# The last group of the last batch in two halves of its queries, and every table of places new

## The chip, the cores and the metric

The kernel runs on one core of a Trainium2 chip. What counts is the device time of one launch, in microseconds. Five engines work through five separate streams of instructions, each strictly in the order in which it is written, and meet only at semaphores: TensorE (PE), VectorE (DVE), ScalarE (ACT), GpSimd (POOL) and SyncE (SP), which issues nearly all DMAs. An engine that stands at a wait holds back everything behind it.

## What is computed

```python
x = _layernorm(x + attention(x, Wq, Wk, Wv, Wo))          # x: 8 x 512 x 512, f32
x = _layernorm(x + int8_ffn(x, weight, bias))

def attention(x, Wq, Wk, Wv, Wo):       # 16 query heads of 32, 4 key heads
    scores = einsum('bhqd,bhkd->bhqk', q, k) / sqrt(32)
    return einsum('bhqk,bhkd->bhqd', softmax(scores), v) reshaped @ Wo

def int8_ffn(x, weight, bias):          # rows of x and of weight rounded to int8
    acc = einsum('bnd,od->bno', x_q, w_q)
    return acc * x_scale * w_scale + bias
```

## The kernel before

There are eight batches of 512 tokens. In one batch the sixteen query heads are worked off in four **groups** (i) of four heads (j), the keys in four tiles (kt) of 128. One head against one key tile is a **unit**; a batch has 64, and a group 16. `segment` on each engine walks the 64 units, and the tables `FIRST`, `MIDDLE` and `LAST` (batch 0, batches 1 to 6, batch 7) and the tuples below them say in which unit an engine does each other piece. So a number in a table is a place in a queue, not a time. One batch's segment also carries the front of the next batch (transposes, projections K, V, Q) and the tail of the batch before (output projection, first layer norm, int8 product, second layer norm).

For unit u PE multiplies keys by queries into `s_bank` (L457, for a group ahead; DVE takes row maxima, L1030) and again, transposed and with the maximum subtracted, into `st_bank` (`scores_t`, L494). ACT takes the exponentials of it into `probs` (L825), 128 keys by 512 queries at once. PE multiplies these by V (`pv`, L513, into `o_bank`), once for four heads. POOL adds the exponentials of the key tiles up (L1238, `prob_sum`), and PE sums that over the keys by ones (`sums`, L548, into `z_bank`). Then comes the **division** of a group, each step waiting for the one before: ACT Ln and Exp (L831, L833), DVE `correct` (L1057), `scale_o` (L1064, takes `o_bank`), `normalize` (L1069), then the **split** into two parts: ACT `o_split_hi` (L860) and DVE `o_split_lo` (L1075). The output projection (`out_proj`, all passes on L400) takes a token tile t of 128 rows and three passes for each group.

In the last batch the first three groups' passes are done early, as filler (`last_pieces`); group 3 waits for its division, which covers all 512 queries. Its own `pv` and sums are `LAST_PV` and `last_sums`. After unit 63 the four token tiles go through `last_tail`: DVE statistics (L1085, L1087), POOL inverse deviation `inv_std` (L1250 to L1255, the power on L1253), ACT `normalize1` (L867), DVE `scale_of_x` (L1099 to L1105), ACT `round_x` (L877), PE `xq_transpose` (L623), ACT `xq_evacuate` (L889), PE `ffn` (L637), DVE `rescale` (L1111), `residual2` (L1120) and statistics, POOL `inv_std`, ACT `normalize2` (L895), and SP stores the tile (L1365). In `last_tail` the order is the same four times over: on PE transpose and int8 product of tile 0, then of tile 1, and so on.

Of the kernel before, what the change touches and what calls it, by code (L numbers as in the profile page):

```python
# [5 lines left out]
F32 = mybir.dt.float32  # L6
# [39 lines left out]
FIRST_V_PE = (1, 3, 4)  # L46
FIRST_AT = dict(v_act=3, vt_pe=5, vt_act=6, max_pe=0, max_act=0, max_dve=0, stack_act=3, q2_act=1, q2_dve=1)
# [6 lines left out]
PV_AT = (15, 15, 21, 23, 28, 28, 39, 39, 47, 50, 54, 55, 62, 62, 72, 72)  # L54
# [34 lines left out]
FIRST = dict(
    front_pe={Q3: (7, 8), 0: (10,), 1: (11,), 2: (11,), 3: (11,), K: (15, 16, 18, 20), Q0: (24, 26), V: (30, 32), VT: (38,), Q1: (41, 43, 44), Q2: (48, 52)},  # L90
    front_act={Q3: 7, 0: 10, 1: 10, 2: 10, 3: 12, K: 19, Q0: 27, V: 34, VT: 37, Q1: 45, Q2: 52},
    front_dve={Q3: 9, 0: 10, 1: 11, 2: 15, 3: 15, K: 21, Q0: 28, Q1: 46, Q2: 52},
    sums_pe=(19, 22, 36, 52),
    inv_act=(13, 22, 38, 53),
    correct_dve=(6, 23, 39, 53),
    scale_dve=(3, 25, 41, 57),
    norm_dve=(13, 27, 42, 60),
    max_pe=(12, 27, 43, 59),
    max_hi_act=(14, 26, 42, 59),
    max_lo_dve=(14, 27, 44, 60),  # L100
    o_hi_act=(10, 27, 48, 61),
    o_lo_dve=(9, 30, 50, 62),
    load_x_sp=(0, 3, 7, 8))
# [1340 lines left out]
```

## Time and profile before

| | us |
|---|---|
| median of 3 runs | 766.16 |
| lowest, highest | 765.07, 769.26 |
| the profiled execution | 765.29 |
| its span, first to last instruction | 763.4 |
| batch 0, from its first unit | 88.2 (26.4 to 114.6) |
| a middle batch | 88.8 to 89.4 |
| last batch, units 0 to 47 | 60.2 (648.9 to 709.1) |
| from unit 48 to the last output projection | 31.8 (709.1 to 740.9) |
| after it | 22.5 (740.9 to 763.4) |

A batch is bounded by the starts of PE's first L494 of it. The clock that the throttle granted was full speed up to 743.0 us and half of it from there to the end. The wait tables name who released an engine; a wait of PE is lost time only where PE has nothing behind it that could fill it, which in a strict queue is everywhere.

### The profile page before, as it was taken

The page shows a single profiled execution, that of the slowest core. Times are in us where ns is not written, and L with a number is a line of the kernel's source. Part 1 is how long each engine was busy: PE and PEld are TensorE (multiplying, and loading weights), DVE is VectorE, ACT ScalarE, POOL GpSimd, SP SyncE. Part 2 cuts the span into 40 slices and gives each one's busy share as a digit, 9 for nine tenths or more (in the row PEclk, how much of TensorE's full clock was granted, in tenths as well). Part 3 has the DMA queues.
Part 4 walks back from the last instruction along what each step waited for, and adds up shares of the span by engine and source line. Part 5 has one row for each costly group of instructions (what it writes and reads, how often), then busy time and mean ns, then how long its engine had stood idle before and what let it go on. Part 6 is the DMA issues. An engine that isn't in the chain of part 4 may idle for free.

```text
span 763.4 us, 12353 instructions
## 1 busy us (share of the span) xinstructions
PE 730.5 (96%) x3725; PEld 429.9 (56%) x3725; DVE 601.8 (79%) x1075; ACT 480.7 (63%) x881; POOL 585.3 (77%) x686
## 2 busy tenths in 40 slices
PE   8989999999999999999999999999999999999984
PEld 7655646665456655666366654666456663645341
DVE  4878868779887798778987798878987789878356
ACT  4356766657666676656776576666766567658634
POOL 6479868579987799687995799877986869865725
PEclk9999999999999999999999999999999999999995
DMA  7452133133323333143241333233331432121201
GB/s 225 123 164 68 36 81 111 49 92 87 110 71 84 91 86 104 56 104 85 77 126 48 93 87 109 72 86 92 80 107 54 105 85 76 33 61 53 81 27 56
DMA packets 56577, 65.58 MB, mean 86 GB/s; under 512 B 25664, under 2 KB 27712, under 8 KB 56512
## 3 DMA queue, kind: packets, MB, share of 16 engines
q1 hardware_dynamic: 55664, 62.68, 29.7%
q0 software_dynamic: 784, 2.10, 1.1%
q8 instruction: 31, 0.51, 0.3%
q14 instruction: 34, 0.28, 0.1%
q10 hardware_dynamic: 64, 0.02, 0.0%
HBM read 20.71 MB, written 8.39 MB: 38 GB/s over the span
## 4 chain that ended last, share of the span: by engine, by line
PE 52%; SPq 11%; POOL 11%; DVE 8%; issue 8%; ACT 5%; DMA 2%; POOLq 2%; DVEq 0%; ACTq 0%
SPq L367 10%; PE s_bank L457 9%; PE oz_bank L513 9%; POOL prob_sum L1238 8%; PE st_bank L494 8%; PE tail_bank L400 8%; PE front_bank L400 7%; DVE row_max L1030 4%; PE oz_bank L548 4%; ACT probs L825 2%; DMA xq_sb<-round_sb 2%; PE front_bank L407 2%; PE tail_bank L637 1%; POOLq L1254 1%; POOL x_tok L1266 1%
## 5 line engine op out<-in xcount | busy, mean ns | idle before, releaser
L825 ACT ACTIVATE probs<-st_bank 128x512 f32<-128x512 f32 x512 | 293.1, 595 | 157.8 <-PE st_bank L494 155.4
L1030 DVE TENSOR_REDUCE row_max<-s_bank 128x1 f32<-128x512 f32 x496 | 327.4, 681 | 65.2 <-PE s_bank L457 63.8
L1238 POOL TENSOR_TENSOR prob_sum<-prob_sum,probs 128x512 f32<-128x512 f32 x236 | 296.3, 1284 | 0.0
L457 PE MATMUL s_bank<-k_stack,q_stack 96*128 96x512 f32 x496 | 216.4, 438 | 8.3 <-DVE row_max L1030 7.2
L1238 POOL TENSOR_TENSOR prob_sum<-probs 128x512 f32<-128x512 f32 x128 | 161.4, 1284 | 76.5 <-PE oz_bank L548 39.1
L494 PE MATMUL st_bank<-q_stack,k_stack 98*128 98x512 f32 x512 | 205.2, 403 | 1.7 <-ACT probs L825 1.1
L457 PEld LDWEIGHTS s_bank<-k_stack,q_stack 96*128 96x128 f32 x496 | 93.2, 188 | 120.7 <-issue 51.8
L513 PE MATMUL oz_bank<-probs,v_tok 128*32 128x512 f32 x1024 | 128.4, 601 | 0.9 <-DVE neg_max L1049 0.6
L494 PEld LDWEIGHTS st_bank<-q_stack,k_stack 98*128 98x128 f32 x512 | 96.9, 190 | 24.7 <-ACT probs L825 9.0
L513 PEld LDWEIGHTS oz_bank<-probs,v_tok 128*32 128x32 f32 x1024 | 24.3, 108 | 57.0 <-issue 51.4
L1250 POOL TENSOR_TENSOR rs<-mv,small 128x1 f32<-128x1 f32 x64 | 12.1, 189 | 47.6 <-DVE mv L1087 47.4
L400 PE MATMUL tail_bank<-wo_hi,o_hi 128*128 128x512 f32 x116 | 47.2, 407 | 0.0
L400 PE MATMUL front_bank<-x_hi,wq_hi 128*128 128x512 f32 x116 | 47.1, 406 | 0.0
L400 PE MATMUL tail_bank<-wo_lo,o_hi 128*128 128x512 f32 x116 | 46.2, 398 | 0.0
L400 PE MATMUL front_bank<-x_lo,wq_hi 128*128 128x512 f32 x116 | 45.8, 395 | 0.0
L400 PE MATMUL tail_bank<-wo_hi,o_lo 128*128 128x512 f32 x116 | 45.8, 395 | 0.0
L400 PE MATMUL front_bank<-x_hi,wq_lo 128*128 128x512 f32 x116 | 45.5, 392 | 0.0
L1253 POOL TENSOR_TENSOR rs<-rs,small 128x1 f32<-128x1 f32 x64 | 35.1, 548 | 10.5 <-issue 1.6
L1266 POOL TENSOR_TENSOR x_tok<-x_tok,bias 128x512 f32<-128x512 f32 x28 | 36.0, 1284 | 7.2 <-ACT round_sb L877 7.2
L1082 DVE TENSOR_TENSOR y_sb<-tail_bank,y_sb 128x512 f32<-128x512 f32 x28 | 19.3, 688 | 20.7 <-PE tail_bank L400 19.4
L548 PE MATMUL oz_bank<-prob_sum,ones 128*32 128x512 f32 x248 | 33.0, 603 | 1.7 <-POOL prob_sum L1238 1.7
L770 ACT CAST x_hi<-front_bank 128x512 fp32r<-128x512 f32 x27 | 15.8, 587 | 28.3 <-PE front_bank L407 28.3
(190 smaller groups left out, 998.7 us busy)
## 6 DMA issues: line engine op xcount, KB each, us to landing
q_stack<-q_parts SPq DMA_DIRECT2D x348, 64.0 KB, 2.0
x_tok<-in_L_attn_x SPq DMA_DIRECT2D x36, 256.0 KB, 3.0
y_sb<-in_L_attn_x SPq DMA_DIRECT2D x28, 256.0 KB, 2.7
out<-z_sb SPq DMA_DIRECT2D x28, 256.0 KB, 2.0
k_stack<-k_parts SPq DMA_DIRECT2D x84, 64.0 KB, 2.0
q_stack<-o_lo SPq DMA_DIRECT2D x24, 64.0 KB, 2.0
probs<-in_L_attn_Wq SPq DMA_DIRECT2D x1, 1024.0 KB, 7.1
prob_sum<-in_L_attn_Wo POOLq DMA_DIRECT2D x4, 256.0 KB, 4.5
```

What stands on the lines that cost most here:

```text
L367: eng.dma_start(dst[r * HEAD:(r + 1) * HEAD, j, :].bitcast(F32), part[j * HEAD:(j + 1) * HEAD, :]).then_inc(done, 16)
L400: last = nc.tensor.matmul(dst, left(c), right(c), start=(n == 0), stop=(n == PASSES - 1), skip_group_check=True)
L457: nc.tensor.matmul(s_bank[:, qt % 2, :], q_stack[0:STACK, i, j, qt * P:(qt + 1) * P], k_stack[0:STACK, p, j, :], start=True, stop=True).th ...
L494: nc.tensor.matmul(st_bank[:, j % 2, :], k_stack[0:STACK_M, p, j, kt * P:(kt + 1) * P], q_stack[0:STACK_M, i, j, :], start=True, stop=True ...
L513: last = nc.tensor.matmul(o_bank[rows, :], v_tok[:, p, kt, rows], probs[:, kt, j, :], start=(kt == 0), stop=(kt == QT - 1), skip_group_che ...
L548: last = nc.tensor.matmul(z_bank[j * HEAD:(j + 1) * HEAD, :], ones[:, 0:HEAD], addend[:, j, :], start=(n == 0), stop=(n == len(addends) - ...
L825: nc.scalar.activation(probs[:, kt, j, :], st_bank[:, j % 2, :], ACT.Exp, scale=SCALE).then_inc(exp_done, 1)
L1030: nc.vector.tensor_reduce(row_max[:, i % 2, j * QT + qt:j * QT + qt + 1], s_bank[:, qt % 2, :], AX_X, ALU.max).then_inc(max_done, 1)
L1082: nc.vector.tensor_tensor(w["y"], w["bank"], w["y"], ALU.add).then_inc(y_done, 1)
L1238: nc.gpsimd.tensor_tensor(prob_sum[:, j, :], first, probs[:, kt, j, :], ALU.add).then_inc(sum_done, 1)
L1253: nc.gpsimd.tensor_tensor(rs[:, t, 1:2], rs[:, t, 0:1], small[:, 0:1], ALU.pow)
L1266: nc.gpsimd.tensor_tensor(w["xb"], w["xn"], bias[:], ALU.add).then_inc(xb_done, 1)
```

## The change

Group 3 of the last batch is worked off in two halves of 256 queries: the units 48 to 55 are the first half (h = 0), 56 to 63 the second, and each unit now is a **pair** of heads. PE issues two multiplications of 256 columns instead of one of 512, ACT takes both heads in one instruction (128x2x256), POOL adds pairs of heads, and `pv`, the sums, the division and the split are done once for each half on 256 columns. The second half has banks of its own (`tail_bank` for the sums, a half of `s_bank` for the product with V). Token tiles 0 and 1 need only the first half, tiles 2 and 3 the second as well. The four tiles no longer follow one fixed pattern: `LATE_TILES`, `LATE_WO` and the others give every step of every tile its own place in units 46 to 95. Buffers of tiles 0 and 1 move out of `probs`, which the second half still uses. The bias of tiles 0 and 1 waits for `round_done` instead of `xn_done`. All numbers in `FIRST`, `MIDDLE` and `LAST` are new as well, most by one to three units, and three products with V of group 2 come before unit 48 that came behind it.

```diff
-PV_AT = (15, 15, 21, 23, 28, 28, 39, 39, 47, 50, 54, 55, 62, 62, 72, 72)
+PV_AT = (15, 15, 23, 23, 28, 28, 39, 39, 47, 50, 53, 55, 62, 62, 72, 72)
 MIDDLE = dict(
-    sums_pe=(6, 19, 37, 53),
+    sums_pe=(6, 18, 37, 52),
-    unround_act=(21, 31, 41, 49),
+    unround_act=(19, 31, 43, 48),
-    turn_sp=(24, 33, 42, 47),
+    turn_sp=(21, 30, 42, 49),
-    ffn_pe=(30, 35, 49, 57),
+    ffn_pe=(29, 36, 49, 57),
-    rescale_dve=(31, 35, 49, 59),
+    rescale_dve=(31, 36, 49, 58),
-    rstd2_pool=(37, 42, 56, 63),
+    rstd2_pool=(33, 42, 58, 63),
-    norm2_act=(34, 46, 55, 63))
+    norm2_act=(33, 45, 55, 63))
 LAST = dict(
-    norm_dve=(8, 28, 40, 56),
+    norm_dve=(8, 24, 42, 53),
-    o_hi_act=(8, 27, 43, 57),
+    o_hi_act=(10, 27, 42, 52),
...
-LAST_WO_PE = ((46, 69, 67), (48, 78, 56), (48, 74, 79), (65, 71, 69))
-LAST_SUMS_PE = 63
-LAST_STEPS = dict(res1=2, rstd1=0, norm1=0, maxx=7, round=4, bias=20, xqt=7, xq=6, ffn=9, rescale=12, res2=14, rstd2=30, norm2=32)
-LAST_TILE = 2
-LAST_PV = {12: 57, 13: 59, 14: 59}
+LATE_PV = ((54, 54, 54, 57), (59, 61, 61, 64))
+LAST_PV = {8: 42, 9: 44, 10: 47, 11: 47}
+LATE_ADDS = ((51, 51), (56, 59))
+LATE_SUMS = ((55, 57), (63, 66))
+LATE_WO = ((46, 60, 49, 61), (52, 61, 52, 62), (66, 66, 67, 71), (69, 70, 75, 81))
...
+            z, o = ((z_bank, o_bank), (tail_bank, s_bank[:, 1, :]))[h]
...
+                if halves_of(b, i) == (0, 1):
+                    h, kt, pair = late_unit(u)
+                    for e in range(2):
+                        last = nc.tensor.matmul(st_bank[:, u % 2, e * (S // 2):(e + 1) * (S // 2)],
+                                                k_stack[0:STACK_M, p, 2 * pair + e, kt * P:(kt + 1) * P],
+                                                q_stack[0:STACK_M, i, 2 * pair + e, h * (S // 2):(h + 1) * (S // 2)], start=True, stop=True)
+                    last.then_inc(st_done, 1)
...
+                    nc.scalar.activation(probs[:, kt, 2 * pair:2 * pair + 2, h * (S // 2):(h + 1) * (S // 2)],
+                                         st_bank[:, u % 2, :].rearrange("p (e c) -> p e c", e=2), ACT.Exp, scale=SCALE).then_inc(exp_done, 1)
```

On PE, at the end of the program, before (the last products of tiles 0 to 3 with `wo`, then tile by tile transpose L623 and int8 product L637):

```order
L400 MATMUL tail_bank<-wo_hi,o_hi 128x512 [waits o_lo_done,o_hi_done]
L400 MATMUL tail_bank<-wo_lo,o_hi 128x512
L400 MATMUL tail_bank<-wo_hi,o_lo 128x512
L623 MATMUL st_bank<-ident_half,x_tok 128x128 [waits round_done]
L623 MATMUL st_bank<-ident_half,x_tok 128x128 x3
L637 MATMUL st_bank<-w_int,probs 128x512 [waits xqt_read]
L637 MATMUL st_bank<-w_int,probs 128x512 x3
L623 MATMUL st_bank<-ident_half,x_tok 128x128 [waits round_done]
```

The same place now (L681 transposes, L695 is the int8 product, L624 adds the residual, L416 is `wo`):

```order
L416 MATMUL oz_bank<-wo_hi,o_hi 128x512 [waits o_lo_done,o_hi_done]
L416 MATMUL oz_bank<-wo_lo,o_hi 128x512
L416 MATMUL oz_bank<-wo_hi,o_lo 128x512
L681 MATMUL s_bank<-ident_half,x_tok 128x128 [waits round_done]
L681 MATMUL s_bank<-ident_half,x_tok 128x128 x3
L624 MATMUL oz_bank<-x_tok,ident 128x512 [waits x_tok_in3]
L695 MATMUL s_bank<-w_int,round_sb 128x512 [waits xqt_read]
L695 MATMUL s_bank<-w_int,round_sb 128x512 x3
L416 MATMUL oz_bank<-wo_hi,o_hi 128x512 [waits o_lo_done,o_hi_done]
L416 MATMUL oz_bank<-wo_lo,o_hi 128x512
L416 MATMUL oz_bank<-wo_hi,o_lo 128x512
L681 MATMUL oz_bank<-ident_half,x_tok 128x128 [waits round_done]
```

Tile 1's transpose and int8 product (and tile 0's, a few rows ahead) now stand between the last products with `wo`, not behind them.

On POOL, in each middle batch around the end of group 2, before (L1266 adds the bias, L1250 to L1255 is `inv_std` of tile 2, L1238 adds exponentials):

```order
L1266 TENSOR_TENSOR x_tok<-x_tok,bias 128x512 [waits round_done]
L1250 TENSOR_TENSOR rs<-mv,small 128x1 [waits mv2_done]
L1251 TENSOR_TENSOR rs<-mv,small 128x1
L1253 TENSOR_TENSOR rs<-rs,small 128x1
L1255 TENSOR_TENSOR rs<-rs 128x1
L1238 TENSOR_TENSOR prob_sum<-probs 128x512 [waits exp_done,z_done] x4
```

And now:

```order
L1372 TENSOR_TENSOR x_tok<-x_tok,bias 128x512 [waits round_done]
L1322 TENSOR_TENSOR prob_sum<-probs 128x512 [waits exp_done,z_done] x2
L1356 TENSOR_TENSOR rs<-mv,small 128x1 [waits mv2_done]
L1357 TENSOR_TENSOR rs<-mv,small 128x1
L1359 TENSOR_TENSOR rs<-rs,small 128x1
L1361 TENSOR_TENSOR rs<-rs 128x1
L1322 TENSOR_TENSOR prob_sum<-probs 128x512 [waits exp_done,z_done] x2
```

The inverse deviation of tile 2 moved behind two of the additions of group 3.

On ACT, the end of the program now, from the last exponentials on (L866 exponentials, L891 and L893 Ln and Exp of a division, L921 `o_split_hi`, L928 `normalize1`, L938 `round_x`, L956 `normalize2`); before, all 64 exponentials stood ahead of the division and of every piece of the last batch's tail:

```order
L956 ACTIVATE z_sb<-z_sb,rs 128x512 [waits rs2_done]
L891 ACTIVATE inv_sum<-oz_bank 128x256 [waits z_done,norm_done]
L893 ACTIVATE inv_sum<-inv_sum 128x256 [waits ln_done]
L866 ACTIVATE probs<-st_bank 128x2x256 [waits st_done] x3
L921 CAST o_hi<-oz_bank 128x256 [waits wo_done,norm_done]
L866 ACTIVATE probs<-st_bank 128x2x256 [waits st_done] x2
L956 ACTIVATE z_sb<-z_sb,rs 128x512 [waits rs2_done]
L866 ACTIVATE probs<-st_bank 128x2x256 [waits st_done]
L928 ACTIVATE k_parts<-front_bank,rs 128x512 [waits rs1_done]
L891 ACTIVATE inv_sum<-tail_bank 128x256 [waits z_done,norm_done]
L893 ACTIVATE inv_sum<-inv_sum 128x256 [waits ln_done]
L938 ACTIVATE x_tok<-k_parts,x_scale 128x512 [waits xq_turned,xinv_done]
```

The first half's division now stands among the second half's exponentials, and two `normalize2` of the batch before stand there too.

## Rows read from the trace of the kernel before

**Rows 1.** The page, busy time of each engine.
```profile
PE 730.5 (96%) x3725; PEld 429.9 (56%) x3725; DVE 601.8 (79%) x1075; ACT 480.7 (63%) x881; POOL 585.3 (77%) x686
```

**Rows 2.** Busy time by stretch: stretch, length, engines, granted clock, DMA share, GB/s.
```profile
26.40:114.60 88.20, 82.88 (x416) 49.00 (x417) 67.92 (x117) 55.77 (x109) 61.26 (x50) 1.00 0.34 88
470.60:559.50 88.90, 87.49 (x450) 52.15 (x449) 74.17 (x134) 58.30 (x108) 73.28 (x85) 1.00 0.32 88
648.90:709.10 60.20, 57.75 (x293) 31.58 (x292) 46.14 (x84) 40.78 (x74) 42.78 (x51) 1.00 0.18 52
709.10:740.90 31.80, 31.80 (x171) 14.70 (x169) 14.59 (x27) 15.58 (x27) 12.75 (x22) 1.00 0.18 56
740.90:763.40 22.50, 9.46 (x33) 3.63 (x32) 14.10 (x32) 10.78 (x16) 12.50 (x34) 0.55 0.12 47
```

**Rows 3.** Waits of PE, 114 to 649: total, times, longest.
```profile
PE s_bank L457 <- DVE row_max L1030: 5.5, 15, 0.5
PE tail_bank L637 <- DMA xq_sb<-round_sb: 2.1, 5, 0.7
PE oz_bank L548 <- POOL prob_sum L1238: 1.1, 5, 0.3
```

**Rows 4.** Waits of PE in the last batch, 648 to 741.
```profile
PE st_bank L494 <- ACT probs L825: 1.1, 2, 0.9
PE s_bank L457 <- DVE row_max L1030: 0.6, 2, 0.5
```

**Rows 5.** Timeline (start, length, idle before) of POOL, ACT, SP, a middle batch.
```profile
548.72 0.19 POOL L1255 TENSOR_TENSOR rs<-rs 128x1 f32<-128x1 f32 x1
548.87 5.00 POOL L1238 TENSOR_TENSOR prob_sum<-probs 128x512 f32<-128x512 f32 x4
...
550.08 0.80 ACT L895 ACTIVATE z_sb<-z_sb,rs 128x512 f32<-128x512 f32 x1
...
553.77 0.58 SPq L1365 DMA_DIRECT2D out<-z_sb  x1
```

**Rows 6.** Timeline of PE: one transpose set, then the end of the program.
```profile
134.62 0.60 PE L407 MATMUL front_bank<-ident,x_tok 128*128 128x128 f32 x4
...
730.12 1.04 PE L513 MATMUL oz_bank<-probs,v_tok 128*32 128x512 f32 x8
...
740.28 0.39 PE L400 MATMUL tail_bank<-wo_lo,o_hi 128*128 128x512 f32 x1
740.52 0.40 PE L400 MATMUL tail_bank<-wo_hi,o_lo 128*128 128x512 f32 x1
...
745.33 1.89 PE L637 MATMUL st_bank<-w_int,probs 128*128 128x512 bf16 x4 [0.69 <-ACT probs L889]
...
754.35 1.89 PE L637 MATMUL oz_bank<-w_int,probs 128*128 128x512 bf16 x4 [0.69 <-ACT probs L889]
```

**Rows 7.** Timeline of DVE, POOL and ACT: tile 0's chain, and tile 3's last step.
```profile
738.86 0.70 DVE L1085 BATCH_NORM_STATS2 stats<-front_bank 128x6 f32<-128x512 f32 x1 [2.33 <-PE front_bank L400]
...
747.26 0.76 DVE L1111 SCALAR_TENSOR_TENSOR st_bank<-st_bank,x_scale,w_scale 128x512 f32<-128x512 f32 x1 [1.31 <-PE st_bank L637]
...
748.90 0.69 DVE L1120 TENSOR_TENSOR probs<-st_bank,probs 128x512 f32<-128x512 f32 x1
...
751.82 0.19 POOL L1255 TENSOR_TENSOR rs<-rs 128x1 f32<-128x1 f32 x1
...
760.22 0.81 ACT L895 ACTIVATE probs<-probs,rs 128x512 f32<-128x512 f32 x1 [2.19 <-POOL rs L1255]
```

**Rows 8.** Groups by shape, 655 to 763.4: busy and mean ns, idle before.
```profile
L494 PEld LDWEIGHTS st_bank<-q_stack,k_stack 98*128 98x128 f32 x57 | 10.4, 189 | 10.0 <-ACT probs L825 7.5 <-issue 1.1
...
L637 PE MATMUL tail_bank<-w_int,xq_sb 128*128 128x512 bf16 x16 | 4.2, 382 | 0.0
...
L831 ACT ACTIVATE inv_sum<-oz_bank 128x512 f32<-128x512 f32 x5 | 3.0, 591 | 0.9 <-PE oz_bank L548 0.9
...
L853 ACT ACTIVATE neg_max<-oz_bank 16x128 fp32r<-16x128 f32 x3 | 0.8, 266 | 1.6 <-PE oz_bank L564 1.6
```

More of the change, by code:

```diff
@@ L89 @@
-FIRST = dict(
[L90 to L103, printed above, removed]
@@ L159 @@
-LAST_TILE = 2
-LAST_PV = {12: 57, 13: 59, 14: 59}
-def last_tail():
-    return [(step, t) for _, t, step in sorted((at + t * LAST_TILE, t, step) for t in range(4) for step, at in LAST_STEPS.items())]
+WO_HI_ACT = (2, 5, 7, 8)
+WEIGHT_DVE = (9, 15, 31, 38)
+WEIGHT_ROUND_ACT = (9, 17, 31, 38)
+WEIGHT_T_PE = (13, 21, 33, 46)
+WEIGHT_CLIP_DVE = (12, 20, 35, 49)
+WEIGHT_INT_ACT = (17, 25, 34, 50)
+WEIGHT_LOAD_SP = (3, 8, 20, 21)
+SPREAD = dict(diagonal=42, spread=55, copy=61)
+LATE_PV = ((54, 54, 54, 57), (59, 61, 61, 64))
@@ L906, in diagonal_scales, with late @@
                     nc.scalar.activation(y_sb[:, o * P:(o + 1) * P], ident[:], ACT.Copy, scale=w_stat[:, 1, o:o + 1]).then_inc(w_diag_done, 1)
+            def late(u):
+                for h in range(2):
+                    if u == LATE_HALVES["inv"][h]:
+                        inverse(B - 1, GROUPS - 1, h)
+                    if u == LATE_HALVES["o_hi"][h]:
+                        o_split_hi(B - 1, GROUPS - 1, h)
+                for t in range(QT):
+                    if u == LATE_TILES["norm1"][t]:
+                        normalize1(B - 1, t)
+                    if u == LATE_TILES["round"][t]:
+                        round_x(B - 1, t)
+                    if u == LATE_TILES["xq"][t]:
+                        xq_evacuate(B - 1, t)
+                    if u == LATE_TILES["norm2"][t]:
+                        normalize2(B - 1, t)
             def segment(b, p, front, tail):
@@ L958, in segment @@
                         diagonal_scales()
+                    if not front:
+                        late(u)
                     if not tail and u == SPREAD["copy"]:
@@ L984, in _ @@
             segment(B - 1, 1, front=False, tail=True)
-            inverse(B - 1, GROUPS - 1)
-            o_split_hi(B - 1, GROUPS - 1)
-            for step, t in last_tail():
-                if step == "norm1":
-                    normalize1(B - 1, t)
-                if step == "round":
-                    round_x(B - 1, t)
-                if step == "xq":
-                    xq_evacuate(B - 1, t)
-                if step == "norm2":
-                    normalize2(B - 1, t)
+            for u in range(UNITS, LATE):
+                late(u)
         @block.vector
@@ L1181, in segment @@
                         prepare_weight(WEIGHT_DVE.index(u))
+                    if not front:
+                        late(u)
                     if not tail and u in WEIGHT_CLIP_DVE:
@@ L1207, in _ @@
             segment(B - 1, 1, front=False, tail=True)
-            correct(B - 1, GROUPS - 1)
-            scale_o(B - 1, GROUPS - 1)
-            normalize(B - 1, GROUPS - 1)
-            o_split_lo(B - 1, GROUPS - 1)
-            for step, t in last_tail():
-                if step == "res1":
-                    statistics1(B - 1, t)
-                if step == "maxx":
-                    scale_of_x(B - 1, t)
-                if step == "rescale":
-                    rescale(B - 1, t)
-                if step == "res2":
-                    residual2(B - 1, t)
-                    statistics2(B - 1, t)
+            for u in range(UNITS, LATE):
+                late(u)
         @block.gpsimd
@@ L1323, in _ @@
             segment(B - 1, front=False, tail=True)
[L1324 to L1331 removed]
+            for u in range(UNITS, LATE):
+                late(u)
         @block.sync
```

361 lines of the change are left out of this document (227 added, 134 removed).

## Prediction, made before the changed kernel ran

> **What bounds the kernel now.** I read the page's busy times first: PE is busy for 96% of the span, DVE and POOL for 79% and 77% [rows 1]. The busy times by stretch say where that holds [rows 2]. In batch 0 PE idles for 5.3 of 88.2 us, in a middle batch for 1.4 of 88.9, in units 0 to 47 of the last batch for 2.5 of 60.2, and from unit 48 to the last output projection (31.8 us) not at all. Behind that, 22.5 us, PE works for 9.5, the clock falls to half, and no engine is busy for more than 14.1: a chain of steps bounds it. The table of waits then says what stops PE in the batches between [rows 3, 4], and the timelines show the place on POOL that the new tables touch and the chain at the end [rows 5 to 7]. The span is 763.4 in an execution of 765.29, so 1.9 lie around it; the median, 766.16, is 0.9 above that execution. I sum against 765.29 and add 0.9.
>
> **Batch 0 and the middle batches: -0.6 and -1.2.** No work is added there, pieces move by one to three units. PE's waits from 114 to 649 are 8.7 us in 25 places [rows 3], so six batches can gain 1.4 each at most. Of the three kinds the new places touch two. The int8 product at unit 35, which waits for a transpose by DMA (2.1 in 5 times), goes to unit 36, and the rounding ahead of that DMA stays: up to 0.4 a batch. Sums of group 2 go from unit 53 to 52 while six passes of Q1 move behind the sums of group 1: PE comes to the sums some 1.4 - 0.5 = 0.9 us later than POOL's chain of additions requires, so its 0.2 a batch goes. Together 0.6 a batch. Against this stands POOL's inverse deviation of tile 2, now behind two additions. It ended at 548.9 and `normalize2` of that tile started on ACT at 550.08 [rows 5]; two additions take 1.25 each (5.00 for four), so it ends at 551.4 or, as the second waits for its exponential behind ACT's division, some 0.3 later, and ACT starts 1.3 to 1.7 late. Behind it on ACT are the exponentials that PE's `scores_t` of unit 58 on need. There PE waits for DVE's maxima anyway, about 1 us a batch (5.5 in six [rows 3]), and most of the delay falls into that. The store on SP is no later: it went out at 553.77 behind twelve other DMAs [rows 5]. I charge 0.4 of the 0.6, which leaves -0.2 a batch, -1.2 in six. Both ends are kept: -0.7 and +1.3 a batch. In batch 0 a transpose of the weights on PE moves four units behind its rounding instead of two (up to -1), the four transposes of x now stand in one unit (up to +0.5): -0.6, between -1.5 and +1.
>
> **Last batch, units 0 to 47: +1.0.** The division of group 0 is pulled together (`normalize` at unit 24 instead of 28, the split on ACT at 27 as before), so ACT no longer stands in front of unit 28's exponential; that wait reached PE with 0.9 of the 1.1 us [rows 4]. With the 0.6 for maxima and half of the rest I take 2.0 of the 2.5 idle us off, between 0.5 and 2.5. Three products with V come in ahead of unit 48, each 1.04 in the trace [rows 6], say 1.0 in a stream: +3.0. Unit 48 starts at 709.1 + 1.0 = 710.1.
>
> **From unit 48 to the last output projection: +2.0.** The same three products leave it: -3.0. Transposes and int8 products of tiles 0 and 1 come in, now at full clock: 4 x 0.1 for the transposes (0.60 for a set of four with its end [rows 6]) and 1.0 for the product (four of 382 ns overlapping [rows 8]), so 1.4 a tile: +2.8. Twice as many groups of `pv` and sums of half the columns, each with its handover: +0.5. The sixteen pairs of 256 columns: what is disputed is the weight load, since each half needs its own. No row shows 256 columns. From below two halves cost one whole, +0.0; from above the load's 189 ns [rows 8] are the step, 0.38 a pair against 0.24 (740.28 to 740.52 [rows 6]), +2.3. I take 0.04 a pair, +0.6, because the transposes, 128 columns behind a load of 128 each, took 0.60 for four with the last one's way to the end in it [rows 6]: the load alone cannot need more than 0.15.
> That row is where a rule can be set beside the trace: the Trainium skill, page "TensorE: Matmul & The Clock Gate", section "Back-to-back issue gap", gives 262 cycles for 256 columns and 518 for 512, by which a pair would cost nothing extra and the sum would be 0.6 lower.
>
> Then come the new waits, since the division of the first half now runs among work of other engines. On ACT `normalize1` of the previous batch's tile 3 stands behind the exponential of unit 50 and needs statistics that DVE and POOL finish some 3 us after PE's projection in unit 47; `normalize2` of tile 2 stands ahead of the first half's Ln. Each holds the next exponentials, and PE's queue with them. PE has fillers behind (tile 1's first six passes, an int8 product, the sums of group 2), and I count 1.1 us that they don't cover, between 0 and 4. The halves themselves are short: ACT took 266 ns for 128 columns and 591 for 512 [rows 8], so some 0.37 for 256, and the seven steps of a division some 3.3 us. For the second half PE has eighteen passes, a residual, a transpose and an int8 product as cover, 6 us. Sum: -3.0 + 2.8 + 0.5 + 0.6 + 1.1 = +2.0, so 33.8 us, and the last projection ends at 743.9.
> The Trainium skill says in "Perfetto Trace Analysis", section "Optimizing Scalar/DVE Operations", that ACT and DVE pay for each instruction and gain by larger ones where they are saturated. Rows 8 agree on the first part (128 columns cost 45% of 512, not 25%), and the price is in the 3.3 us.
>
> **Behind it: -5.8.** Before, four tiles went through PE, ACT, PE one after another, 3.01 us each (745.33 to 754.35 for three [rows 6]). Now tiles 0 and 1 are through, and the end is tile 3's own chain. I take it from tile 0's of before [rows 7]: 738.86 to the end of `rescale` at 748.02 is 9.2; `residual2` and statistics 1.7; inverse deviation to 752.0, 1.4; `normalize2` 0.8; from the end of the last one (761.03) to the end of the span 2.4. That is 15.5. PE's idle time ahead of it lets the clock fall again, as before (0.55 in the last stretch [rows 2]), so the int8 product keeps its 1.89. The way from PE to DVE adds 0.1, and tile 2's product and DVE steps, which stand ahead of tile 3's, 1.1: 16.7 instead of 22.5. Bounds: 15.6 and 19 (a full step of 3.0 behind tile 2).
>
> **Sum:** -0.6 - 1.2 + 1.0 + 2.0 - 5.8 = -4.6. Span 758.8, execution 760.7, median **761.6**.
>
> **The rivals.** *The end gives back more (0.14), 757.5.* PE's 1.1 us of new waits stay out, tiles 2 and 3 overlap without a loss, and the middle gains its 0.6 a batch: -1.1 - 0.6 - 2.4. For it: PE had no idle time in 709 to 741. Against: each division has a waiter on three engines.
> *Half of it is lost in queues (0.30), 764.9.* The second half's exponentials come late, because ACT stands at the previous batch's `normalize1` and `normalize2`, each behind POOL's inverse deviation, and POOL's additions for the halves (1.25 a pair of heads) stand in that same queue. Two such stands of 1.0 beyond the 1.1, and the middle gains nothing (+1.2): +3.3 on the forecast.
> *Slower (0.14), 770.6.* One mechanism: POOL's inverse deviation of tile 2 in every middle batch [rows 5]. If PE's waits for maxima don't cover ACT's delay, 1.3 us a batch are lost on PE, +7.8, and the small gain goes, +1.2. It decides from the point where ACT's delay is longer than the 1 us for which PE stands there now. For it: 1.3 to 1.7 is longer than 1. Against: only the exponentials of units 56 and 57 are touched, PE needs them two units later and has an int8 product between.
> That the change doesn't do what it says is no case: the new order on PE shows tiles 0 and 1 between the last projections.
>
> **How the numbers follow.** The forecast has 0.42, with a range of its own of 759.8 to 763.4. About 0.5%, 3.8 us, is what a measurement can tell, so faster means below 762.3: 0.36 of the forecast and 0.14 of the first rival, 0.50. Same: 0.06 and 0.30, 0.36. Slower: 0.14. The range for 8 in 10 runs from 757.0 to 768.5: it leaves out the far end of the gain and most of the slower case.
>
> **What would show it.** Right: middle batches between 88.3 and 89.1; unit 48 near 710; the last product with `wo` 33 to 35 us after unit 48; the last tile's statistics to the end 16 to 17.5; a pair's two multiplications starting 0.12 to 0.15 apart. Wrong: middle batches of 90 and a new wait of `st_bank` for ACT near unit 58; a wait of several us on PE ahead of group 3's first passes; transposes of tile 3 a full 3 us behind those of tile 2.

## The result, and the profile after it

The changed kernel took 763.0 us (median of 12 runs, 760.69 to 765.39), the kernel before 767.36 (12 runs, 764.85 to 769.26). The ratio is 0.9948, with a 95% interval of 0.9935 to 0.996: 4.0 us faster, 3.1 to 5.0. Forecast were 4.6. The two profiled executions hide this. That of before, 765.29, was one of its fastest, that of after, 765.31, one of the slowest, and both have a span of 763.4. So the two traces serve for places and durations here, and the ratios of runs for sums. Part of the difference between executions lies where nothing was forecast: the first `scores_t` of batch 0 starts at 27.4 after the change and at 26.4 before, and in the other kernels below anywhere between 26.6 and 27.6.

The page of the changed kernel, busy time of each engine, as [rows 1]:

```profile
PE 727.7 (95%) x3768; PEld 434.9 (57%) x3797; DVE 603.6 (79%) x1079; ACT 483.0 (63%) x884; POOL 586.7 (77%) x686
```

Busy times by stretch of the changed kernel, columns as in [rows 2]: batch 0, one middle batch, units 0 to 47 of the last, unit 48 to the last product with `wo`, and what lies behind:

```profile
27.40:115.90 88.50, 84.05 (x416) 48.86 (x416) 68.18 (x117) 56.10 (x109) 60.52 (x49) 1.00 0.33 87
562.40:652.40 90.00, 87.43 (x446) 52.64 (x449) 74.36 (x134) 58.44 (x108) 73.44 (x85) 1.00 0.33 86
652.40:713.30 60.90, 59.09 (x316) 32.21 (x316) 46.29 (x84) 40.27 (x73) 44.06 (x48) 1.00 0.22 56
713.30:746.90 33.60, 32.14 (x232) 18.45 (x233) 19.83 (x43) 20.56 (x38) 15.30 (x35) 1.00 0.14 44
746.90:763.40 16.50, 4.81 (x16) 1.72 (x16) 9.18 (x20) 6.85 (x10) 8.65 (x23) 0.58 0.17 64
```

The last stretch is 16.5 us instead of 22.5, and the stretch ahead of it 33.6 instead of 31.8. The middle batch shown is longer than any of before. PE's waits in the middle batches of the changed kernel (total, times, longest), to be set beside [rows 3]:

```profile
PE s_bank L473 <- DVE row_max L1100: 4.4, 15, 0.8
PE tail_bank L695 <- DMA xq_sb<-round_sb: 2.6, 3, 1.1
PE st_bank L518 <- DMA q_stack<-neg_max: 2.5, 6, 0.8
PE oz_bank L591 <- POOL prob_sum L1322: 0.9, 5, 0.2
PE tail_bank L695 <- POOL prob_sum L1322: 0.8, 2, 0.4
```

Waits for maxima fell from 5.5 to 4.4. The wait for the transposing DMA did not go, and a new one is there: `scores_t` of a new group waits until the DMA of the maxima has landed. The last row is the same wait as the second under another name: this product waits for no addition of POOL, and in all of batches 2 to 6 its first weights load 0.04 us behind the landing of the transposing DMA. So that DMA held PE for 3.4 us in five batches, against 2.1 before. PE's waits from unit 48 of the last batch to its last product with `wo`:

```profile
PE s_bank L552 <- ACT probs L866: 0.4, 1, 0.4
PE front_bank L416 <- DVE o_lo L1148: 0.4, 1, 0.4
PE st_bank L513 <- ACT probs L866: 0.2, 1, 0.2
```

The end in the timelines of PE, DVE and ACT of the changed kernel:

```profile
713.30 0.64 PE L513 MATMUL st_bank<-q_stack,k_stack 98*128 98x256 f32 x4
713.78 0.59 PE L624 MATMUL front_bank<-x_tok,ident 128*128 128x512 f32 x1
...
746.47 0.40 PE L416 MATMUL oz_bank<-wo_hi,o_lo 128*128 128x512 f32 x1
...
747.30 0.69 DVE L1158 BATCH_NORM_STATS2 stats<-oz_bank 128x6 f32<-128x512 f32 x1
...
751.30 1.89 PE L695 MATMUL oz_bank<-w_int,probs 128*128 128x512 bf16 x4 [0.69 <-ACT probs L950]
752.98 0.63 PE L681 MATMUL oz_bank<-ident_half,x_tok 128*128 128x128 f16 x4
...
760.18 0.81 ACT L956 ACTIVATE probs<-probs,rs 128x512 f32<-128x512 f32 x1 [2.18 <-POOL rs L1361]
```

Two things show here. Four multiplications of 256 columns and what follows start within 0.48 us (713.30 to 713.78), so 0.12 each, and a pair costs what one of 512 columns cost, 0.24 [rows 6]. Between products with V or sums both take longer, but alike: 0.43 to the next instruction for the pair at 723.20, 0.44 for the single one at 718.73 of the kernel before. And only two int8 products are left behind the last projection, still at 1.89.

### The profile page after: what moved, and what is told of

Its sections match the earlier page's. It is cut to its first block, busy times and chain, and to the rows that moved or that the text cites. A ratio compares the mean times of both kernels' runs of the same rounds, so it can differ in the third digit from the quotient of the medians.

```text
span 763.4 us, 12478 instructions
## 1 busy us (share of the span) xinstructions
PE 727.7 (95%) x3768; PEld 434.9 (57%) x3797; DVE 603.6 (79%) x1079; ACT 483.0 (63%) x884; POOL 586.7 (77%) x686
## 4 chain that ended last, share of the span: by engine, by line
PE 47%; SPq 15%; issue 11%; POOL 10%; DVE 6%; DMA 5%; ACT 3%; POOLq 2%; DVEq 0%; ACTq 0%
SPq L383 13%; PE s_bank L473 9%; POOL prob_sum L1322 8%; PE st_bank L518 8%; PE front_bank L416 8%; PE oz_bank L537 8%; PE tail_bank L416 6%; PE oz_bank L591 3%; DVE row_max L1100 3%; DMA q_stack<-neg_max 2%; PE tail_bank L695 1%; ACT probs L884 1%; POOLq L1360 1%; SPq L1457 1%; DMA xq_sb<-round_sb 1%
## 5 line engine op out<-in xcount | busy, mean ns | idle before, releaser
L884 ACT ACTIVATE probs<-st_bank 128x512 f32<-128x512 f32 x496 | 285.0, 596 | 152.1 <-PE st_bank L518 147.9
L518 PE MATMUL st_bank<-q_stack,k_stack 98*128 98x512 f32 x496 | 199.4, 403 | 4.3 <-DMA q_stack<-neg_max 3.7
L1322 POOL TENSOR_TENSOR prob_sum<-probs 128x512 f32<-128x512 f32 x124 | 156.6, 1285 | 56.7 <-ACT probs L884 32.6
L537 PE MATMUL oz_bank<-probs,v_tok 128*32 128x512 f32 x992 | 122.4, 600 | 0.9 <-issue 0.5
L518 PEld LDWEIGHTS st_bank<-q_stack,k_stack 98*128 98x128 f32 x496 | 94.1, 190 | 27.1 <-DMA q_stack<-neg_max 7.6
L416 PE MATMUL front_bank<-x_hi,wq_hi 128*128 128x512 f32 x116 | 48.2, 416 | 0.0
L416 PE MATMUL front_bank<-x_lo,wq_hi 128*128 128x512 f32 x116 | 45.9, 396 | 0.0
L416 PE MATMUL front_bank<-x_hi,wq_lo 128*128 128x512 f32 x116 | 45.6, 393 | 0.0
L416 PE MATMUL tail_bank<-wo_hi,o_hi 128*128 128x512 f32 x112 | 45.1, 402 | 0.0
L416 PE MATMUL tail_bank<-wo_hi,o_lo 128*128 128x512 f32 x112 | 44.2, 395 | 0.0
L416 PE MATMUL tail_bank<-wo_lo,o_hi 128*128 128x512 f32 x112 | 44.1, 393 | 0.0
L416 PEld LDWEIGHTS front_bank<-x_hi,wq_hi 128*128 128x128 f32 x116 | 22.0, 189 | 15.8 <-issue 5.2
```

The lines of the kernel that those rows point to most:

```text
L416: last = nc.tensor.matmul(dst, left(c), right(c), start=(n == 0), stop=(n == PASSES - 1), skip_group_check=True)
L518: nc.tensor.matmul(st_bank[:, j % 2, :], k_stack[0:STACK_M, p, j, kt * P:(kt + 1) * P], q_stack[0:STACK_M, i, j, :], start=True, stop=True ...
L537: last = nc.tensor.matmul(o_bank[rows, :], v_tok[:, p, kt, rows], probs[:, kt, j, :], start=(kt == 0), stop=(kt == QT - 1), skip_group_che ...
L884: nc.scalar.activation(probs[:, kt, j, :], st_bank[:, j % 2, :], ACT.Exp, scale=SCALE).then_inc(exp_done, 1)
L1322: nc.gpsimd.tensor_tensor(prob_sum[:, j, :], first, probs[:, kt, j, :], ALU.add).then_inc(sum_done, 1)
```

## Experiments

All were timed against the kernel before. The table cuts each profiled execution into five stretches, at the first `scores_t` of batches 0, 1 and 7, at that of unit 48, and at the start of the last product with `wo` (0.4 ahead of its end, so the last two columns differ a little from the windows above). Times in us. Two columns also hold the clock: in `old_places_new_end`, `deviation_back` and `first_maxima_back` the mean granted clock of batch 0 is 0.98 and not 1.00, and in the first two it came back to the upper level for a while behind the last `wo` (mean 0.75 of that stretch instead of 0.58 in the changed kernel), which makes their 16.1.

| kernel | ratio (95%) | batch 0 | six middle | units 0-47 | to last `wo` | behind |
|---|---|---|---|---|---|---|
| before | 1 | 88.2 | 534.3 | 60.2 | 31.4 | 22.9 |
| changed | 0.9948 (0.9935-0.996) | 88.5 | 536.4 | 60.9 | 33.2 | 16.9 |
| changed_again | 0.9948 (0.9931-0.9966) | 87.9 | 535.0 | 61.0 | 33.2 | 16.8 |
| old_places_new_end | 0.9955 (0.994-0.997) | 90.1 | 536.2 | 60.8 | 33.2 | 16.1 |
| new_places_old_end | 0.9973 (0.9957-0.999) | 88.6 | 534.2 | 60.1 | 31.4 | 22.9 |
| tiles_behind | 1.0002 (0.9989-1.0015) | 87.6 | 535.9 | 60.7 | 30.9 | 25.1 |
| first_maxima_late | 1.0025 (1.001-1.004) | 88.6 | 537.3 | 60.0 | 31.4 | 22.9 |
| first_maxima_back | 0.9909 (0.9891-0.9928) | 88.9 | 531.7 | 60.8 | 33.2 | 16.9 |
| maxima_back | 0.9893 (0.9875-0.991) | 88.2 | 531.9 | 60.6 | 33.2 | 16.9 |
| early_turn | 0.9919 (0.9903-0.9934) | 88.7 | 533.3 | 61.2 | 33.2 | 16.9 |
| deviation_back | 0.9965 (0.9952-0.9979) | 89.6 | 535.9 | 60.8 | 33.2 | 16.1 |
| product_at_38 | 1.0223 (1.0201-1.0245) | 89.1 | 554.7 | 60.6 | 33.2 | 16.9 |
| filled_end | 0.9892 (0.9875-0.9909) | 88.8 | 532.7 | 60.8 | 33.2 | 15.4 |
| all_back_filled | 0.9907 (0.9889-0.9924) | 88.3 | 532.6 | 61.2 | 33.2 | 15.4 |

**1. The two halves of the change apart.** One kernel takes the new last batch with the old tables, one the new tables with the old last batch (`LAST_PV` keeps the last batch's own products with V in their places).

```diff
 # old_places_new_end: tables of batches 0 to 6 as before
-LAST_PV = {8: 42, 9: 44, 10: 47, 11: 47}
+LAST_PV = {2: 23, 8: 42, 9: 44, 10: 47, 11: 47}
 # new_places_old_end: tables of batches 0 to 6 as changed
-LAST_PV = {12: 57, 13: 59, 14: 59}
+LAST_PV = {2: 21, 10: 54, 12: 57, 13: 59, 14: 59}
```

> The changed kernel with all tables of batches 0 to 6 as they were before; only the last batch is new. Theory 1 (the whole gain comes from the last batch, and the new places cost a little, since PE got a new wait for the maxima's DMA): last batch 3.5 us shorter, batches 0 to 6 as before, so 3.5 to 6 us below the kernel before, a ratio of 0.992 to 0.9955, and no wait of st_bank for a DMA from neg_max from batch 1 on. Theory 2 (my prediction: the new places give 1.8 us of the gain): a ratio of 0.9965 to 0.998.

> The kernel before with the new tables of batches 0 to 6; the last batch is the old one, in one piece. Theory 1 (the new places cost a little): 0 to 2.5 us above the kernel before, a ratio of 1.000 to 1.003, with middle batches of 89.4 and a wait of st_bank for the DMA from neg_max. Theory 2 (the new places gain 1.8 us): a ratio of 0.9977, middle batches of 88.8.

The new end alone gives 0.9955, 3.4 us, at the edge of theory 1; the last batch takes 60.2 + 31.4 + 22.9 = 114.5 in the trace of before and 60.8 + 33.2 + 16.1 = 110.1 in this one, or 61.0 + 33.2 + 16.8 = 111.0 in `changed_again`, where the clock did not come back. That PE would not wait for the maxima's DMA with the old places did not come true: the trace has 0.6 us in two such waits. The new places alone give 0.9973, 2.1 us (0.8 to 3.3), which is my 1.8 and not the small loss of theory 1, though the trace of that run shows nothing of it (534.2 for the six middle batches against 534.3). The product of both, 0.9928, lies just beyond the interval of the change itself (0.9935 to 0.996) and is itself known to about 0.002 only, so that they disturb each other is possible, but not shown.

**2. Does the gain come from the halves or from the place of tiles 0 and 1?**

```diff
-LATE_TILES: xqt=(68, 71, 81, 82), xq=(71, 71, 78, 79), ffn=(70, 75, 82, 95), ...
+LATE_TILES: xqt=(82, 84, 86, 88), xq=(82, 84, 86, 88), ffn=(83, 85, 87, 95), ...
```

> The changed kernel with the halves kept, but transposes and int8 products of tiles 0 and 1 behind the last product with wo, all four tiles one after another as before. Theory 1 (the halves pay only because they let tiles 0 and 1 through among the last projections): the stretch behind the last product with wo is again 20 to 22.5 us instead of 16.7, that from unit 48 to it 31 us instead of 33.3, so 2 to 3.5 us above the changed kernel, a ratio of 0.9975 to 1.000. Theory 2 (the halves shorten the last division itself and the place of the tiles matters little): the ratio stays at 0.995.

The whole gain is gone: 1.0002. The stretch to the last `wo` is 30.9 again, without the two tiles' products, and what lies behind is 25.1, even more than before. Its trace says why it is more: ACT's reading of tile 0 stood behind the rounding of tile 3 in my order, and PE waited for it:

```profile
742.44 0.40 PE L681 MATMUL front_bank<-ident_half,x_tok 128*128 128x128 f16 x4
749.22 1.89 PE L695 MATMUL front_bank<-w_int,round_sb 128*128 128x512 bf16 x4 [6.38 <-ACT round_sb L950]
750.91 0.63 PE L681 MATMUL s_bank<-ident_half,x_tok 128*128 128x128 f16 x4
```

So some 2 us of the loss belong to that order, and the rest is the three steps of 3.0 us between int8 products, as in [rows 6]. The halves are needed to let tiles 0 and 1 through, since before them no tile's division is done in time. That they give nothing by themselves is not shown as strictly: this run has them in an order that costs those 2 us, and one without that cost was not made.

**3. The new wait.** Both put maxima of the middle batches back, once all three, once the first only, and one carries the first one's new place into the kernel before.

```diff
 # maxima_back (changed kernel; first_maxima_back: only 14 and 13 of the first entries become 11)
-    max_pe=(14, 26, 44, 60),
-    max_hi_act=(13, 26, 44, 59),
-    max_lo_dve=(13, 26, 45, 60),
+    max_pe=(11, 26, 43, 60),
+    max_hi_act=(11, 26, 42, 59),
+    max_lo_dve=(13, 27, 43, 60),
 # first_maxima_late (kernel before)
-    max_pe=(11, 26, 43, 60),
-    max_hi_act=(11, 26, 42, 59),
+    max_pe=(14, 26, 43, 60),
+    max_hi_act=(13, 26, 42, 59),
```

> The changed kernel with one thing undone in the middle batches: transpose and split of the maxima at their old units (11, 26, 43, 60). Theory 1 (their DMA lands after PE has reached the next group, which costs PE 0.4 to 1.0 us in some batches): the wait of st_bank for the DMA from neg_max is gone from batch 1 on, 1.0 to 2.5 us below the changed kernel, so about 761, a ratio of 0.992 to the kernel before. Theory 2 (that wait is paid in any case, since PE would stand at the next maxima instead): the wait changes its name only, 763, a ratio of 0.9945 to 0.995.

> The changed kernel with only the first maxima of a middle batch at their old units (transpose on PE in unit 11 instead of 14, split on ACT in 11 instead of 13). Theory 1 (the 3.3 us of all maxima put back come from this one place, where the second DMA of the maxima is issued 2.4 us ahead of unit 16 and takes 1.8 to 3.3): 759.5 to 760.5, a ratio of 0.989 to 0.991, no excess at unit 16. Theory 2 (the third maxima, two units later on ACT and DVE, carry the loss at unit 48): at most a third of it, a ratio of 0.993 or above.

> The kernel before with one thing of the change: the first maxima of a middle batch on PE in unit 14 and on ACT in 13 instead of 11 and 11. Theory 1 (this place alone costs what putting it back gains): 2 to 4 us above the kernel before, a ratio of 1.003 to 1.005, and a wait of st_bank for the DMA from neg_max at unit 16. Theory 2 (it costs only beside the other new places): 1.000 to 1.001.

All three went the way of theory 1, but only the second within its numbers: `maxima_back` gave more than expected (0.9893 for 0.992), `first_maxima_late` less (1.0025 for 1.003 to 1.005). Put back, the first maxima give 0.9909 instead of 0.9948; moved late in the kernel before, they cost 0.25%. PE's waits of the middle batches, first in `first_maxima_late`, then in `maxima_back`:

```profile
PE st_bank L494 <- DMA q_stack<-neg_max: 2.0, 3, 1.3
```

```profile
PE s_bank L473 <- DVE row_max L1100: 4.2, 14, 0.8
PE oz_bank L537 <- issue: 1.9, 6, 0.3
PE oz_bank L591 <- POOL prob_sum L1322: 0.9, 5, 0.2
PE st_bank L518 <- DMA q_stack<-neg_max: 0.2, 1, 0.2
```

The chain behind it, from the starts in the traces: the second DMA of the first maxima went out 2.7 us ahead of unit 16 before the change, 2.4 us after it, 3.1 us with the maxima put back, and 1.9 us in `first_maxima_late`. How long the landings took stands in the answer for the tile `neg_max`, before and then after the change:

```profile
DMA to landing us min/median/max: 1.8/1.8/2.2
```

```profile
DMA to landing us min/median/max: 1.8/1.8/3.3
```

With all three back, a wait of 0.3 a batch ("issue") appears at unit 28, and that at unit 36 is shorter by about as much: the second maxima only move it.

A lead of 2.4 covers the median and not the late ones. In the changed kernel's batch 6 (timelines of PE and of SP's queue):

```profile
582.87 0.47 PE L473 MATMUL s_bank<-k_stack,q_stack 96*128 96x512 f32 x1
584.11 0.50 PE L518 MATMUL st_bank<-q_stack,k_stack 98*128 98x512 f32 x1 [0.77 <-DMA q_stack<-neg_max]
```

```profile
580.20 1.16 SPq L1457 DMA_DIRECT2D q_stack<-neg_max  x2
```

That the lead is what counts shows in `maxima_back`: there too the landings at unit 16 were late in two batches (2.6 and 2.8 us), and with a lead of 3.1 PE did not wait for them.

But the late landings are only half of what this place costs. Of the 2.5 us in six waits above, 1.6 in three are at unit 16; the rest is at unit 48. From unit 8 to unit 16 the changed kernel takes 12.43 us in batches 1, 3 and 4, where the landings were not late, and 13.13, 12.89 and 13.35 in batches 2, 5 and 6: 2.1 us for the late ones. With the first maxima put back the same stretch takes 12.10 to 12.12 in all six. So 0.3 a batch, 1.9 us in six, comes with the new place in every batch, and PE is busy all the while. What those 0.3 are is not shown. The stretch in batch 4 (columns as in [rows 2]), changed kernel and then `first_maxima_back`:

```profile
392.76:405.19 12.43, 12.41 (x75) 7.29 (x73) 10.49 (x18) 7.86 (x17) 12.43 (x11) 1.00 0.34 80
```

```profile
391.02:403.14 12.12, 12.12 (x75) 7.20 (x73) 10.41 (x18) 7.71 (x17) 12.12 (x11) 1.00 0.31 83
```

**4. The same kernel once more.**

> The changed kernel once more, beside the others on one chip, with a second profiled execution. Theory 1 (two waits of PE for landings of DMAs, at units 16 and 36, vary from execution to execution): the ratio stays at 0.995, and the excess at unit 16 sits in other batches than 2, 5 and 6. Theory 2 (the waits are fixed by the order): the same batches show it.

The time repeated, and my expectation on the batches fell: batches 2, 5 and 6 again had the late landings at unit 16 (2.8, 2.7 and 3.5 us from the second DMA's issue, against 3.1, 2.8 and 3.3 the first time; 1.8 to 1.9 in batches 1, 3 and 4). That asks for something with a fixed place in the program. The DMA view of four of these stretches in the first trace of the changed kernel shows a candidate: batches 3 and 4 with early landings, then 5 and 6 with late ones (queue and kind: packets, MB, share of the 16 DMA engines; then the kernel's own two DMAs, KB each and median us to landing).

```profile
q1 hardware_dynamic: 64, 0.02, 2.3%
q14 instruction: 1, 0.01, 0.6%
q_stack<-neg_max SPq DMA_DIRECT2D x2, 8.0 KB, 1.8
```

```profile
q1 hardware_dynamic: 64, 0.02, 2.7%
q_stack<-neg_max SPq DMA_DIRECT2D x2, 8.0 KB, 1.8
```

```profile
q1 hardware_dynamic: 64, 0.02, 2.2%
q14 instruction: 1, 0.01, 1.1%
q_stack<-neg_max SPq DMA_DIRECT2D x2, 8.0 KB, 2.3
```

```profile
q8 instruction: 1, 0.02, 2.1%
q1 hardware_dynamic: 64, 0.02, 2.1%
q_stack<-neg_max SPq DMA_DIRECT2D x2, 8.0 KB, 2.7
```

One packet of instructions lies in each of the late ones, but one lies in batch 3's as well. Over all fourteen traces there are 84 such stretches at unit 16: the 31 without a packet landed 1.84 to 1.85 us after the second DMA's issue, and of the 53 with one, 26 took 2.3 to 3.5 us. So a late landing always had a packet beside it, and a packet did not always bring one. It is a coincidence in place and time; a run that moves the packets by themselves was not made.

**5. The wait at unit 36.** The first edit moves the int8 product later, the second the transposing DMA ahead of the twelve DMAs that stack the queries.

```diff
 # product_at_38 (on maxima_back)
-    ffn_pe=(29, 36, 49, 57), rescale_dve=(31, 36, ..), res2_dve=(31, 37, ..), stats2_dve=(31, 37, ..)
+    ffn_pe=(29, 38, 49, 57), rescale_dve=(31, 38, ..), res2_dve=(31, 39, ..), stats2_dve=(31, 39, ..)
 # early_turn (on first_maxima_back)
-    turn_sp=(21, 30, 42, 49),
+    turn_sp=(21, 28, 42, 49),
```

> The changed kernel with all maxima of the middle batches back at their old units, and the int8 product of tile 1 in unit 38 instead of 36, with its three steps on DVE two units later. Theory 1 (the transposing DMA is issued only 2.1 us ahead of unit 36, because SP stands in twelve DMAs of the queries, and takes 2.5 us at least): the wait of 0.1 to 0.5 us a batch at unit 36 goes, 0.5 to 1.5 us below the kernel with the maxima back, a ratio of 0.987 to 0.989. Theory 2 (residual and rescale behind it hold tile 2's projection on the same bank, unit 40): the gain is lost there, 0.989 to 0.991.

> The kernel with the first maxima back at their old units, and one thing more: SP's transposing DMA for tile 1 in unit 28 instead of 30, which puts it ahead of the twelve DMAs that stack the first queries. Theory 1 (the wait at unit 36 comes from SP's queue, since the rounded tile is ready 8.2 us before that unit and the DMA goes out only 1.3 to 2.7 us before it): the wait of tail_bank for that DMA at unit 36 goes, middle batches of 88.0 to 88.3 instead of 88.6, 2 to 3 us below that kernel, so 757 to 758, a ratio of 0.987. Theory 2 (the twelve DMAs, now 2.2 us later, become late for ACT's next split of queries or for the scores): the gain moves there, 0.990 or above.

Why the DMA is late was read rightly, from SP's queue and PE in a middle batch of `first_maxima_back`:

```profile
336.71 7.50 SPq L383 DMA_DIRECT2D q_stack<-q_parts  x12
344.31 1.22 SPq L1473 DMA_TRANSPOSE xq_sb<-round_sb  x1
```

```profile
347.05 0.81 PE L695 MATMUL tail_bank<-w_int,xq_sb 128*128 128x512 bf16 x3 [0.76 <-DMA xq_sb<-round_sb]
```

The rounded tile was ready 8.2 us ahead of unit 36; its DMA stood behind twelve issues for 7.5 us. But neither cure paid. With `early_turn` the wait is gone from PE's table, and waits for maxima came in its place at units 39 and 40 in three of six batches (from 4.0 in 13 to this). The ratio is 0.9919 instead of 0.9909, with overlapping intervals:

```profile
PE s_bank L473 <- DVE row_max L1100: 6.3, 19, 0.7
```

And `product_at_38` cost 24 us, far beyond either theory: 3.8 a batch to hide 0.1 to 0.5. Its waits, of PE and of ACT, in the middle batches:

```profile
PE st_bank L518 <- ACT probs L884: 9.1, 11, 1.6
...
PE tail_bank L416 <- issue: 4.5, 6, 0.8
```

```profile
ACT x_tok L928 <- POOL rs L1361: 24.9, 18, 2.8
```

Tile 2's projection at unit 40 found its bank still taken by tile 1's later residual (0.74 to 0.76 us of PE a batch, the second row). ACT stood in `normalize1` for 24.9 us instead of 9.8, and at unit 49 PE stood behind ACT for 1.3 to 1.6 us a batch.

**6. POOL's inverse deviation, my slower rival.**

```diff
-    rstd2_pool=(33, 42, 58, 63),
+    rstd2_pool=(33, 42, 56, 63),
```

> The changed kernel with POOL's inverse deviation of tile 2 back in unit 56 instead of 58. My slower rival (its delay reaches PE by way of ACT): 1 to 7 us below the changed kernel, a ratio of 0.987 to 0.9935. The other theory (PE stands 0.36 us for maxima there in any case, so nothing of it arrives): no change, 0.995.

0.9965 against 0.9948: nothing gained by putting it back, rather the reverse, though the intervals overlap. In its trace PE's waits for the sums are longer than in the changed kernel (0.9 in 5), and POOL, which now has the deviation ahead of two more additions, waits 44.2 us for statistics instead of 39.9:

```profile
PE oz_bank L591 <- POOL prob_sum L1322: 2.0, 5, 0.6
```

**7. The clock at the end.** `fill` multiplies into a bank that nobody reads any more.

```diff
+def fill(n):
+    for _ in range(n):
+        nc.tensor.matmul(st_bank[:, 1, :], o_hi[:, slot_of(B - 1, 0), 0:P], wo_hi[:, 0, :], start=True, stop=True)
 # fill(12) behind the last late_out_proj, fill(2) behind xq_transpose of tiles 2 and 3
```

> The kernel with the first maxima back at their old units, and sixteen multiplications whose result nobody reads, twelve behind the last product with wo and two behind each of the last two sets of transposes. Theory 1 (the clock falls to half because PE stands idle for 3 us there, and the last two int8 products cost 1.89 us instead of 1.03 for it): both products at 1.03, the end 1 to 2 us shorter, a ratio of 0.988 to 0.990. Theory 2 (the end is bound by DVE, POOL and ACT steps between, PE's products only shift within them; or the fillers come late themselves): 0.991, no change.

> Both gains together: the changed kernel with all maxima of the middle batches back at their old units (0.9893 to the kernel before by itself) and the sixteen filling multiplications at the end, behind which the stretch from the start of the last product with wo to the end was 15.4 us instead of 16.5 to 16.9. If the two are independent, 1.3 us below the one with the maxima back: 758 to 758.8, a ratio of 0.987 to 0.988. If the filled end gives nothing beyond the spread of executions: 0.989 to 0.990.

The stretch behind the last product, and its two int8 products, in `filled_end`:

```profile
742.90:758.10 15.20, 6.86 (x33) 3.66 (x31) 9.37 (x21) 7.02 (x10) 8.89 (x23) 0.86 0.18 69
```

```profile
747.35 1.04 PE L703 MATMUL oz_bank<-w_int,probs 128*128 128x512 bf16 x4 [0.23 <-ACT probs L958]
...
749.83 1.04 PE L703 MATMUL oz_bank<-w_int,probs 128*128 128x512 bf16 x4 [0.17 <-ACT probs L958]
```

With PE busy in between, the mean granted clock of the stretch is 0.86 instead of 0.58, the products take 1.04 instead of 1.89, and the end is 1.5 us shorter in both traces (15.4 for 16.9). The ratios don't confirm it: 0.9892 against 0.9909 without the filling, but 0.9907 against 0.9893 in the other pair, above both of its expectations. What it is worth in the median stays open, the more so as the clock came back at the end of two traces without any filling (16.1 in the table). Five kernels, `first_maxima_back`, `maxima_back`, `early_turn`, `filled_end` and `all_back_filled`, beat the kernel before and the changed one (0.9892 to 0.9919 against 0.9948); among the five the intervals overlap.

## Why the prediction was right, and where it was not

**The sum, 4.6 forecast, 4.0 measured.** The end carried it, as argued; the middle did not do what its working says. The steps cannot be added up from traces: the one of before is 2.1 below the median of its kernel, and the two of the changed kernel are 0.0 and 2.3 us shorter, not 4.0. By ratios the end alone gave 3.4 (2.8 forecast) and the new places alone 2.1 (1.8 forecast), 5.5 together against the 4.0 of both at once; where the rest went is open.

**Batch 0, -0.6:** 88.5 and 87.9 in two executions against 88.2. Not to be told from nothing.

**Middle batches, -1.2: this step missed.** The traces of the change have +2.1 and +0.7, and the mark that I had set, 88.3 to 89.1 a batch, was left by five of six batches of the first (88.7 to 90.0). Four parts of the step failed. *"the rounding ahead of that DMA stays: up to 0.4 a batch"*: the rounding was never what it waited for; SP's queue was, and the wait did not shrink (3.4 and 2.9 us in the two traces, 2.1 before). Of those 2.1, moreover, only 1.5 were at unit 35, the rest at unit 30. *"so its 0.2 a batch goes"*, of the sums of group 2: the waits of that row sit at unit 6, once in each of batches 2 to 6, and still do (1.1 in 5 before, 0.9 in 5 after); the row covers a whole stretch, and I gave it a place that it does not show. *The charge of 0.4 for POOL's inverse deviation*: putting it back gained nothing, and no wait for ACT near unit 58 is in the trace. *What was left out*: the transposes of the first maxima moved three units, and I wrote only of waits that exist, not of the 2.7 us by which that DMA had led, nor of what the place itself costs. The lead fell to 2.4 with landings of up to 3.3. Putting this one place back gives 3 us in the ratios (0.9948 against 0.9909); in the traces the stretch from unit 8 to 16 gives 4.0, half of it late landings. Waits for maxima, which the prediction left as they were in the middle, fell by 1.1.
What the other new places give is of my size: by itself the set, first maxima included, gave 2.1 us against 1.8 forecast for batches 0 to 6. Taking the shortest of six for each stretch of eight units, a middle batch sums to 88.0 before and 87.75 after. That is 0.27 a batch shorter (I had 0.2), while the means of the same batches are 89.05 and 89.4. So the size that agrees is luck as far as its parts go: none of the three that the sum was made of did what it was to do.

**Units 0 to 47, +1.0:** +0.8 in both traces. The three products with V brought 2.8 us of PE's time for the 3.0 forecast. Unit 48 started at 713.3 and 711.2, not near 710, as the batches ahead were longer.

**Unit 48 to the last `wo`, +2.0:** +1.8 (31.4 to 33.2). The term for pairs was mis-sized: 0.6 forecast, 0 measured, as a pair takes as long as one of 512. There the page "TensorE: Matmul & The Clock Gate" of the Trainium skill, section "Back-to-back issue gap", which makes two of 256 columns (524 cycles) about as long as one of 512 (518), had the better number than my reading of the transposes. The term for new waits, 1.1, was of the right size: PE idled 33.60 - 32.14 = 1.5, and `normalize1` and `normalize2` of the batch before did not bring the stand of a microsecond each that a rival had: the longest wait for ACT there is 0.4. A pair's two started 0.12 apart behind passes of `wo` or another pair; behind products with V or sums it was 0.22, outside my mark of 0.12 to 0.15, and no loss, since a single one takes as long there.

**Behind it, -5.8:** -6.0. Tile 3's own chain bounds it: statistics at 747.30, 0.8 behind the start of the last product, then 16.1 to the end (15.5 in the sum), with two int8 products at 1.89.

**The rivals.** *The end gives back more* did not come, since PE's new waits did not stay out (1.5) and the middle of the traces lost instead of gaining. *Half of it lost in queues* had the middle's gain at nothing, as the traces have it and the ratios of the places alone don't, but put the loss into ACT's two stands of the last batch, where it was not (its sum is 0.1 too high: 2.0 and 1.2 are 3.2); `product_at_38` shows what such a stand costs when it does come. *Slower*, by POOL's inverse deviation, is refuted by `deviation_back` (0.9965, no gain). The mark that I set for it, "middle batches of 90", did appear (90.0 in batch 6), with another cause: a mark that two causes can leave tells them apart only with the name of the wait beside it.

## What to carry to other kernels

When pieces are placed anew, list for each DMA not only whether somebody waits for it now but by how much it leads its reader, and compare the lead with the longest landing in the trace, not with the median: here a place that leads by 2.4 us instead of 3.1 cost 3 of the 7 us that the change gives without it (0.9909), about half of that by late landings. A wait that ends in a DMA is mended at its queue, and even then look for what comes next: both cures for a wait of 0.1 to 0.9 us ended in another wait. And a move that adds no wait can still lengthen its stretch: compare the stretch itself, batch by batch. At the end of a program, ask which steps could pass through while PE still has work.

## What the runs showed of the hardware

At unit 16, a DMA of 8 KB that lands in 1.84 to 1.85 us when no packet of instructions lies beside it took 2.7 to 3.5 us in the same three batches of two executions, each time with such a packet beside it; in 27 other cases of 53 a packet did it no harm, or little (up to 2.2 us). Two multiplications of 256 columns with a weight load each cost no more than one of 512 with one, 0.24 us, or 0.43 and 0.44 between products with V or sums, although such a load takes 0.19 by itself [rows 8]. In `filled_end`, where PE had something to multiply between its last pieces, the mean granted clock of the end was 0.86 instead of 0.58, and the int8 products took 1.04 us instead of 1.89 at the lower level.
